# The second choice's rows added by the transfer itself in the final stage

## The edit

SP now loads the first choice alone. Once a group of it has landed, POOL starts a transfer of the second choice that adds into the same place (`accum_op=ALU.add`), and VectorE waits for that transfer and no longer for a sum by POOL. POOL waits for the scatters before its first of these transfers, as SP does.

```diff
             y0 = ydram[0:T, :].rearrange("(g p t) n -> g p (t n)", t=G, p=P)
-            y1 = ydram[T:2 * T, :].rearrange("(g p t) n -> g p (t n)", t=G, p=P)
             for g in range(NG):
                 sp.dma_start(ya[:, g * CH:(g + 1) * CH], y0[g]).then_inc(S_ya[g], 16)
-                sp.dma_start(yb[:, g * CH:(g + 1) * CH], y1[g]).then_inc(S_ya[g], 16)
...
             def final_stats(g):
-                dve.wait_ge(S_f1, g + 1)
+                dve.wait_ge(S_yb[g], 16)
...
+            for r in range(RING):
+                pool.wait_ge(S_ys[r], 16 * (-(-(FTILES - r) // RING)))
+
+            y1 = ydram[T:2 * T, :].rearrange("(g p t) n -> g p (t n)", t=G, p=P)
             for g in range(NG):
-                pool.wait_ge(S_ya[g], 32)
-                gp.tensor_tensor(ya[:, g * CH:(g + 1) * CH], ya[:, g * CH:(g + 1) * CH], yb[:, g * CH:(g + 1) * CH], ALU.add).then_inc(S_f1, 1)
+                pool.wait_ge(S_ya[g], 16)
+                gp.dma_start(ya[:, g * CH:(g + 1) * CH], y1[g], accum_op=ALU.add).then_inc(S_yb[g], 16)
```

More of the change, by code:

```diff
@@ L205, in build @@
         S_ya = [sem(f"y_fetched{i}") for i in range(NG)]
-        S_f1 = sem("choices_added")
+        S_yb = [sem(f"y_added{i}") for i in range(NG)]
         S_vv = sem("variance_biased"); S_n1 = sem("rstd_squared"); S_n2 = sem("rstd_error_made"); S_n3 = sem("rstd_refined")
```

## The program it belongs to

```python
x = layernorm(x + attention(x))           # window MLP + top-8 causal attention
xn = rms_norm(x)
scores_topk, idx = top_k(xn @ w_router.T, 2)
weights = softmax(scores_topk)
# for each of the two choices k: down[k] = w_down[idx_k] @ (u * silu(gate))
out = sum_k down[k] * weights[k]
x = layernorm(out + x)                    # mean, variance, eps 1e-5
```

## Baseline

| | |
|---|---|
| median of 3 runs | 334.83 us (332.39 to 334.98) |
| the profiled execution | 332.66 us, span 330.8 us |
| busy PE, DVE, ACT, POOL | 271.1, 247.8, 205.7, 177.6 us |
| last scatters issued, landed | 303.12, 305.28 us |
| first load of the final stage issued | 305.64 us |
| POOL's time to issue one indirect transfer of expert_out (L1356) | 0.98 us |
| qT loads, kT loads, stores: median from issue to landing | 5.1, 5.7, 2.3 us |

### Its profile

How to read it: one execution, slowest core, us unless ns; L and a number is a source line. 1 busy time by engine, 2 the same in 40 slices (tenths; PEclk the granted TensorE clock), 3 DMA queues, 4 the chain that set the end, 5 groups by cost and what they waited for, 6 DMA issues and landing times.

```text
span 330.8 us, 7232 instructions
## 1 busy us (share of the span) xinstructions
PE 271.1 (82%) x1654; PEld 206.3 (62%) x1654; DVE 247.8 (75%) x957; ACT 205.7 (62%) x564; POOL 177.6 (54%) x173
## 2 busy tenths in 40 slices
PE   4998958989997979797887999989999999992000
PEld 1554545668785657585774867778888888881000
DVE  0558659998776999989983677887777777872295
ACT  2657866567686778586756476545666565652096
POOL 0596880000044657054737555777777777775470
PEclk9999999999999999799997899999999999998555
DMA  6950000000001711010104442114444431110885
GB/s 213 365 173 2 0 0 2 2 0 2 1 26 42 263 63 54 11 33 32 44 24 117 124 106 66 58 58 116 113 120 128 120 88 48 45 52 17 303 300 159
DMA packets 26076, 28.87 MB, mean 87 GB/s; under 512 B 5029, under 2 KB 20647, under 8 KB 25652
## 3 DMA queue, kind: packets, MB, share of 16 engines
q1 hardware_dynamic: 20196, 17.28, 17.4%
q0 software_dynamic: 4848, 10.60, 9.9%
q10 hardware_dynamic: 992, 0.53, 0.6%
HBM read 17.27 MB, written 11.58 MB: 87 GB/s over the span
## 4 chain that ended last, share of the span: by engine, by line
PE 44%; DVE 16%; issue 14%; POOL 10%; ACT 7%; DMA 4%; SPq 2%; DVEq 0%; ACTq 0%; POOLq 0%
PE PS L557 8%; PE PS L537 6%; POOL spare L1316 6%; PE PS L539 5%; PE PS L538 4%; PE PS L464 4%; PE PS L546 4%; POOL spare L1320 3%; PE PS L439 2%; PE PS L527 2%; DVE pr L913 2%; ACT kT L826 2%; DMA wup<-in_muT 2%; PE PS L451 2%; POOL expert_out L1356 2%
## 5 line engine op out<-in xcount | busy, mean ns | idle before, releaser
L1343 POOL DMA_INDIRECT buckets<-rows,posi x64 | 64.6, 1010 | 89.9 <-DVE posi L1023 72.3
L764 ACT ACTIVATE sg<-PS 128x256 f32<-128x256 f32 x71 | 27.3, 385 | 35.2 <-PE PS L539 33.0
L1356 POOL DMA_INDIRECT expert_out<-sil,xg x39 | 38.3, 983 | 19.4 <-DVE sil L1148 9.4
L1129 DVE TENSOR_TENSOR hh<-PS,sg 128x256 f32<-128x256 f32 x71 | 30.1, 424 | 23.7 <-ACT sg L764 23.3
L557 PE MATMUL PS<-wdn,hT 128*128 x284 | 44.7, 280 | 0.7 <-DVE sil L1148 0.6
L464 PE MATMUL PS<-vp,pT 128*128 128x128 f32 x288 | 39.7, 285 | 4.1 <-DVE xres L925 3.5
L439 PE MATMUL PS<-kT,qT 128*128 128x512 f32 (+3 forms) x96 | 36.9, 494 | 3.4 <-ACT kT L652 2.7
L464 PEld LDWEIGHTS PS<-vp,pT 128*128 128x128 f32 x288 | 36.0, 198 | 6.0 <-issue 4.6
L557 PEld LDWEIGHTS PS<-wdn,hT 128*128 128x128 f32 x284 | 37.7, 193 | 1.7 <-issue 1.3
L1356 POOL DMA_INDIRECT expert_out<-pr,ex x32 | 31.4, 983 | 9.7 <-issue 7.3
L537 PE MATMUL PS<-spare,xgl 128*128 x71 | 35.4, 499 | 0.9 <-DVE hh L1129 0.2
(11 more groups left out here) (176 smaller groups left out, 624.4 us busy)
## 6 DMA issues: line engine op xcount, KB each, us to landing
xg<-buckets SPq DMA_DIRECT2D x39, 65.5 KB, 1.9
ex<-buckets SPq DMA_DIRECT2D x32, 65.5 KB, 1.9
xres<-in_mu POOLq DMA_DIRECT2D x1, 2048.0 KB, 12.2
wup<-in_wupT SPq DMA_DIRECT2D x1, 2048.0 KB, 8.2
qT<-expert_out SPq DMA_DIRECT2D x8, 256.0 KB, 5.1
kT<-expert_out SPq DMA_DIRECT2D x8, 256.0 KB, 5.7
out<-kT SPq DMA_DIRECT2D x8, 256.0 KB, 2.3
wup<-in_muT SPq DMA_DIRECT2D x1, 1024.0 KB, 9.2
```

The lines of the kernel that those rows point to most:

```text
L764: ac(sg[:, j % 2, :], PS[:, 1 + j % 2, HIDDEN:2 * HIDDEN], ACT.Silu).then_inc(S_si, 1)
L1129: tt(hh[:, j % 2, :], PS[:, 1 + j % 2, 0:HIDDEN], sg[:, j % 2, :], ALU.mult).then_inc(S_h, 1)
L1343: gp.indirect_dma_start(buckets, bass.IndirectOffsetOnAxis(ap=posi[:, g % SLOTS, k, t:t + 1], axis=0), rows[:, g % SLOTS, t, k, :], None). ...
L1356: gp.indirect_dma_start(ydram, bass.IndirectOffsetOnAxis(ap=row_of(j)[:, D:D + 1].bitcast(I32), axis=0), out_of(j), None, bounds_check=PAI ...
```

## A guess before measuring

It took the last 25 us as bound by a serial pair of transfers at the start (1 us late) and full DMA engines, with 1 us for stores: together about 2, up to 4 us late, 337.0 us, range 333.5 to 343.0.

## On the chip

The edit cost 1.5% of the run time.

The changed kernel takes 338.05 us (median of 13 runs, 335.76 to 341.64) against 334.07 us for the kernel before (13 runs, 332.39 to 336.09). The measured ratio is 1.0147 with a 95% interval of 1.0115 to 1.0179: slower by about 1.5%. That ratio is taken over the fast runs; the two medians given here stand 3.98 us or 1.2% apart, so the loss is best read as 1.2 to 1.5%. The profiled execution took 337.03 us with a span of 335.2 us, 4.4 us or 1.3% over the 330.8 of before.

A forecast was written before the change was run, and what follows sets the result against it.

The forecast's parts named there:

- Sums of POOL hidden, all but the first two: Final stage: POOL sums a group in 1.31 us, VectorE begins one every 1.81, so only the first two sums cost time.
- Load, then issue, then add: Start of final stage: y0 load lands, POOL issues (1.0 to 1.9 us), transfer lands in 2 to 3.5; 1 us late.
- More bytes on full engines: Final stage: adding rereads 2.1 MB besides 4.2; 6.3 MB take 17 to 18 us, last sum about 325 against 324.06.
- Stores that meet the adding transfers, 1 us: End of final stage: the stores (2.1 MB) meet the adding transfers on the DMA engines, for another 1 us.
- The bandwidth term: Final stage: DMA engines at 353 to 369 GB/s need 17 to 18 us for 6.3 MB, so the last sum lands late.
- The other side, 334 us if adding costs what a plain load does: Start of final stage: group 1 ready at 312.4, VectorE and ScalarE start 0.8 us earlier; 334 us, not slower.
- The other end, 343 us if adding transfers take 2.8 us a group: Final stage: adding transfers of 2.8 us a group would give 343 us.

## Review

### Why the forecast held, and which of its steps did not

The prediction was 337.0 us, in a range of 333.5 to 343.0. It gave within 1% the chance 0.49 and slower by over 1% the chance 0.42. Measured were 338.05 us and a ratio of 1.0147 (1.2% by the medians). So the time was in the range and on the side of the forecast, and the second likeliest outcome came. The forecast added 2.2 us where about 4 were lost, and it came from partly wrong terms. That it ended only 1 us off is in part luck: it started from 334.83 us, the median of three runs of the kernel before, and the median of 13 was 334.07.

**The main cause.** The second choice's rows now travel after the first choice's and not beside them, so that the first groups are complete 4.4 us later, and everything behind them moves by that. From the issue of the first load to the statistics of group 1 it is 7.58 us before and 11.97 us after; from there to the end it is 17.58 and 17.56 us. The trace of the changed kernel shows it: the first adding transfer was issued 3.4 us after the first load, no byte of it moved before 313.50, 4.4 us after its issue, when SP's loads had nearly all been moved, and it landed 2.7 us later. Three other runs point the same way. The old kernel, with its plain loads and its sums on POOL, became slower by a ratio of 1.0141 (338.62 us) when SP alone issued all loads of the first choice ahead of all of the second. And with plain loads for the second choice and no sum at all, the ratio was 1.0107 with the wait for the first choice and 1.0021 without it.

| arrangement | first load to group 1's statistics, us | ratio to before |
|---|---|---|
| before: both choices in turn, sum on POOL | 7.58 | 1 |
| plain loads from two queues, no wait, no sum | 8.28 | 1.0021 |
| plain loads, second choice waits for the first, no sum | 10.98 | 1.0107 |
| the change: the same wait, adding transfers | 11.97 | 1.0147 |
| before with all first choices loaded first, sum on POOL | 12.68 | 1.0141 |

Read downwards, the 4.39 us of the change are 0.70 for issuing the second choice from POOL's queue (with 1.27 us for the sum already saved), 2.70 for the wait and 0.99 for adding. These are differences of one profile each. The ratios, timed apart, give the same order but for the last two rows, which they do not separate. The intervals of the two ratios with plain loads (0.9983 to 1.0060 and 1.0053 to 1.0162) overlap by a little. That of the plain loads behind the wait overlaps widely with that of the change (1.0115 to 1.0179), so the 0.99 us for adding rest on the profiles alone. Of them 0.84 us lie before the first byte of POOL's queue (4.43 us after the issue against 3.59), while SP's loads moved at 178 GB/s from 311 to 312 against 334 with the plain transfers; why the loads slowed there is open.

**Sums of POOL hidden, all but the first two: right.** It said that POOL sums a group in 1.31 us while VectorE begins one every 1.81, so that eight sums taken away free nothing but the start. From group 1 to the end nothing changed, 17.58 against 17.56 us.

**Load, then issue, then add: right in kind, mis-sized.** The first load was to land at 308.0 and landed at 308.47, and POOL was to spend 1.0 us on issuing and spent 0.98. The 1.0 was taken from a transfer of another kind and fitted by luck: plain loads of this shape kept POOL busy for 0.54 us. The landing was the miss: 3 to 4.5 us in all from the start of the issue, where it measured 7.15. This put group 0 at 312.5 when it was 316.2, and the lateness at 1 us when it was 4.4. Three runs size the 7.15 us: alone on the engines an adding transfer takes 4.20 us; when only three more loads of the first choice had been sent behind that of its own group, it took 4.33; with all eight it takes 7.15. A plain load in its place still takes 5.91. Alone, the first byte moves 1.6 us after the issue; with the eight loads ahead, 4.4 us after it. From the first byte to the landing it is 2.6 and 2.7 us, so the mis-sized part is the wait behind the loads. The prediction named the loads in flight, and gave them too little: the trace of before had 5.1 and 5.7 us as the median landing of these very loads, and it used 2 to 3.5.

**More bytes on full engines: right in amount, wrong in its bearing.** It said that reading the sum's other half again makes 6.3 MB of work and the last sum lands near 325. The packets of the adding transfers did take 2.13 times the time of those of the same plain bytes (46.5% against 21.8% of the engines' time in 25 us), and the rate fell from 353 to 205 GB/s from 315 to 320. The last of them, issued at 316.0, with 9.5 us as the longest landing of the eight, was in by about 325.5. But VectorE came to group 7 only at 328.47, as the chain had started late. The end that was to be 1 us late for want of bytes cost nothing. The Trainium skill, "Collectives: The Full Stack", section "The bandwidth ceiling: the fold count and why AG ≠ RS ≠ AR", says of the adding in a ReduceScatter that its price is two source reads for each piece. The 2.13 here agrees with that in size, though the adding transfers also had more packets (1152 against 640), and no run separates the two.

**Stores that meet the adding transfers, 1 us: wrong.** The stores landed in 2.4 us in the median against 2.3 before, and from group 1 to the end it took 17.56 us against 17.58.

So about 1 us for a late start that would also be the late end, and 1 us for the stores, became the forecast of 2.2 us over 334.83, when it should have been 4.4 for the start and nothing for the rest. The bandwidth term was not idle in general, though. When SP held back its last four loads until the first sum had landed, or kept at most two in flight, the first adding transfer landed sooner (4.33 or about 5.2 us), but the ratios rose to 1.0204 and 1.0208. VectorE now waited for later groups, 3.17 us for group 4 in the first run and for six of the eight groups in the second. In the first, the held loads in their turn stood behind the adding transfers: for 3.3 us after their issue one packet of them moved against 295. Neither arrangement had both an early start and a full supply.

**The other side, 334 us if adding costs what a plain load does: wrong also on its own condition.** With plain loads behind the wait, and no sum at all, the ratio was 1.0107 and not a gain.

**The other end, 343 us if adding transfers take 2.8 us a group: did not come.** From the first sum at 316.22 to the last by about 325.5 it is 1.3 us a group, less than the 1.81 in which VectorE takes one.

### What to carry to other kernels

When the last stage is a pipeline whose slowest engine is already fed, only the moment at which its first groups are complete counts: measure from the first issue to the group that the chain waits for, and compare arrangements by that. A transfer that must follow another pays the second landing in full, and it pays it behind all that has been issued in between; take its landing from the rows of transfers under that load, not from the quickest one. Where transfers come from two queues, ask which have been issued first, and look in the trace for the first byte of each queue. Sums moved into the DMA engines are not free where these are already full: they were bought here with engines at 205 GB/s and no longer 353, to relieve an engine that nobody waited for after the first two groups.

### What the runs showed of the hardware

- An adding transfer of 256 KB from HBM into SBUF took 4.20 us from issue to landing with nothing else in flight, 0.98 of it the issue on POOL. The Trainium skill, "DMA: Bandwidth & Descriptors", section "Anatomy of one DMA — SWDGE (gpsimd) path", fits 2.0 us plus the bytes over 436 GB/s for a transfer; by that it would be about 2.6 us (an estimate), so this one took longer.
- In these runs the bytes of the two queues moved in the order of issue. Issued after eight loads of SP, POOL's first transfer moved no byte for 4.4 us (adding) or 3.6 us (plain), until those loads were nearly through; loads of SP issued after four adding transfers stood back for 3.3 us, with one packet against 295. Issued side by side, both moved at the same time (684 and 581 packets from 308.5 to 318). Why this is so, no run shows.
- From 315 to 320, with hardly anything but adding transfers under way, the DMA engines moved 205 GB/s at a busy share of 1.13; plain loads of the same rows moved 353 at 0.99 in the same window of the kernel before.
- The issue of an adding transfer kept POOL busy for 1.01 us in the median, that of the plain one of the same shape for 0.54 us (first the changed kernel, then the plain loads; ns, min/median/max):

```profile
L1371 POOL DMA_DIRECT2D qT<-expert_out x8: 842/1014/1322, 309.1 to 316.0; - x8
```

```profile
L1371 POOL DMA_DIRECT2D kT<-expert_out x8: 537/539/607, 309.0 to 315.5; - x8
```

It was not expected that adding would cost POOL too.
